# Where TensorE asks for a PSUM bank: at the stage whose operand the bank's reader makes, and between two masked products

### What is the reference?

```python
# x, adj: (128, 128, 256) and (128, 128, 128); nodemask: (128, 128)
x = layernorm(x + (adj @ (x @ W + b)) / adj.sum(-1, keepdims=True))          # layer 0

q, k = split(x @ Wqk); v = x @ Wv                                            # layer 1
w = inv_scale * mask * einsum('bid,bid->bi', q, adj @ (k * mask[..., None]))
x = layernorm(x + softmax(w, axis=1)[:, :, None] * v)

q, k, v = heads(x @ WqT + bq), heads(x @ WkT + bk), heads(x @ WvT + bv)      # layer 2, 8 heads of 32
s = einsum('bhqd,bhkd->bhqk', q, k) * SCALE * (adj + adj)[:, None]
x = layernorm(x + einsum('bhqk,bhkd->bhqd', softmax(s), v) @ WoT + bo)

H = (adj != 0); D = 1 / (H @ adj[:, 0]); Be = 1 / H.sum(axis=1)              # layer 3, Dh = 512
conv = lambda x, W, b: D * (H @ (Be * (H.T @ (x @ W.T)))) + b
h = layer_norm(relu(conv(x, W1, b1)), gamma, beta)
x = layernorm(x + conv(h, W2, b2) + x)
```

### What does the change do?

`early` leaves out the wait for a bank whose last owner is the stage that made an operand of the coming stage, for the same element; the coming stage's own `need` then waits for the same reader at its start. In ORDER those are h0.2 and h0.3 (owners ax.2, ax.3), cx.1 and cx.2 (owners pt.1, pt.2) and wo.3 (owner cx.3). Between two stages mp the slots are 0 and `room` lets nothing out, so that the wait for the bank of mp.3 stands between mp.2 and mp.3 and not ahead of mp.2. The orders and banks are the same.

```diff
+SOURCE = {"h0": "ax", "xg": "x1t", "v1": "x1t", "v2": "x2t", "cx": "pt", "wo": "cx", "h1": "tx", "y": "mn"}
...
                 for other, og, away in owners:
+                    if (other, og, away) == (SOURCE.get(stage), g, a):
+                        continue
                     later = ((s, 0 if s in per_group else og, away) for s in FOLLOWS.get(other, ()))
                     if not any(s in begun for s in later) and need(read[other], away, None if other in per_group else og):
                         yield
 
             def room(left, free=False):
 
-                if left < group["passes"] and left <= group["slots"] or free:
+                if left < group["passes"] and left <= group["slots"] or free and group["slots"]:
                     next(group["next"], None)
...
                         waits = early(other, og, away, turns[k + 1])
-                        group["slots"] = BANKS[other] + (other in ("at", "ax", "cx"))
+                        group["slots"] = 0 if stage == other == "mp" else BANKS[other] + (other in ("at", "ax", "cx"))
```

### Where does the old version spend its time?

The page is one execution under the profiler, slowest core; times in us unless marked ns, Lnnn a source line. Parts: engine busy times, 40 slices in busy tenths (PEclk is TensorE's granted clock), DMA queues, the critical chain, the costliest instruction groups (busy, mean ns, idle before and its releaser), DMA issues. The chain is left out here.

```text
span 1775.3 us, 51999 instructions
## 1 busy us (share of the span) xinstructions
PE 1739.4 (98%) x15358; PEld 1564.2 (88%) x15358; DVE 1463.3 (82%) x4038; ACT 1454.2 (82%) x4463; POOL 1386.3 (78%) x2825
## 2 busy tenths in 40 slices
PE   7999999999999999999999999999999999999997
PEld 6888888889888898888898888988888988989886
DVE  7888888888888888888888888888888888888886
ACT  5888788888878887888888788878888887888786
POOL 4777778787788777787877887777878778777776
PEclk9999999999999999999999999999999999999999
DMA  4111101111001111011110011110111100111000
GB/s 130 31 43 42 33 18 32 41 41 37 20 25 41 41 41 33 16 34 41 41 36 21 27 41 41 41 32 17 34 41 41 33 23 27 41 41 41 27 6 22
DMA packets 93590, 62.94 MB, mean 35 GB/s; under 512 B 8430, under 2 KB 92924, under 8 KB 93564
## 3 DMA queue, kind: packets, MB, share of 16 engines
q1 hardware_dynamic: 92748, 61.58, 11.6%
q10 hardware_dynamic: 816, 1.05, 0.2%
HBM read 45.82 MB, written 16.78 MB: 35 GB/s over the span
## 5 line engine op out<-in xcount | busy, mean ns | idle before, releaser
L779 ACT ACTIVATE z<-z,z_max 128x128 f32<-128x128 f32 x1024 | 399.3, 397 | 5.4 <-DVE z_max L1119 3.9
L880 POOL TENSOR_TENSOR ln_rs<-ln_ve,minus_half 128x1 f32<-128x1 f32 x640 | 353.2, 552 | 50.0
L878 POOL TENSOR_TENSOR ln_ve<-ln_mv,eps_col 128x1 f32<-128x1 f32 x640 | 122.8, 192 | 178.7 <-DVE ln_mv L1025 175.8
L883 POOL TENSOR_SCALAR ln_nm<-ln_mv,ln_rs 128x1 f32<-128x1 f32 x640 | 171.2, 268 | 110.1 <-POOL ln_rs L880 109.9
L900 POOL TENSOR_TENSOR z<-z,z_rcp 128x1024 f32<-128x1024 f32 x128 | 243.0, 1899 | 8.7 <-DVE z_rcp L1126 5.5
L510 PE MATMUL ps<-w2T,mnT 128*128 128x256 f32 x1536 | 208.6, 284 | 0.0
L510 PE MATMUL ps<-w1T,txT 128*128 128x512 f32 x768 | 205.1, 404 | 0.1
L779 ACT ACTIVATION_READ_ACCUMULATOR z<-z,z_max 128x1 f32 x1024 | 198.2, 194 | 0.0
L510 PEld LDWEIGHTS ps<-w2T,mnT 128*128 128x128 f32 x1536 | 187.8, 188 | 4.2 <-DVE mnT L1035 0.4
L1035 DVE TENSOR_TENSOR mnT<-ps,mnT 128x512 fp32r<-128x512 f32 x128 | 86.8, 678 | 112.1 <-ACT mnT L710 112.0
L1119 DVE TENSOR_REDUCE z_max<-z 128x4 f32<-128x512 f32 x256 | 170.0, 675 | 0.1
(11 more groups left out here) (154 smaller groups left out, 4928.9 us busy)
## 6 DMA issues: line engine op xcount, KB each, us to landing
x_in<-in_x_dram SPq DMA_DIRECT2D x128, 128.0 KB, 2.1
a_hold<-in_adj_dram SPq DMA_DIRECT2D x128, 128.0 KB, 2.2
out_dram<-y_out SPq DMA_DIRECT2D x128, 128.0 KB, 1.7
a_in<-in_adj_dram SPq DMA_DIRECT2D x128, 64.0 KB, 1.9
h<-in_L_gnn_W_dram SPq DMA_DIRECT2D x2, 512.0 KB, 7.3
x<-in_L_gnn_Wqk_dram ACTq DMA_DIRECT2D x1, 512.0 KB, 3.6
y_out<-in_L_gnn_W_dram ACTq DMA_DIRECT2D x1, 256.0 KB, 4.4
y_out<-in_L_gnn_Wv_dram ACTq DMA_DIRECT2D x1, 256.0 KB, 5.3
```

Source lines behind the costliest of these rows:

```text
L779: m = act.activation(z[:, g % 2, h, :], z[:, g % 2, h, :], ACT.Exp, bias=z_max[:, g % 2, h:h + 1], accum_out=z_sum[:, g % 2, h:h + 1])
L878: pool.tensor_tensor(ve[n][:, g:g + 1], mv[n][:, g, 1:2], (eps4_col if n == "ln4" else eps_col)[:, :], ALU.add).then_inc(eps_made[n], 1)
L880: pool.tensor_tensor(rs[n][:, g:g + 1], ve[n][:, g:g + 1], minus_half[:, :], ALU.pow).then_inc(root_made[n], 1)
L883: pool.tensor_scalar(nm[n][:, g:g + 1], mv[n][:, g, 0:1], rs[n][:, g:g + 1], -1.0, ALU.mult, ALU.mult).then_inc(shift_made[n], 1)
```

### How long did it take before?

| | before |
|---|---|
| median of 3 runs | 1778.93 us |
| time of the profiled execution | 1777.09 us |
| its span | 1775.3 us |
| granted TensorE clock | 0.999 of full speed |
| TensorE matmul (PE) busy | 1739.4 us, 98% |
| TensorE weight load (PEld) busy | 1564.2 us, 88% |
| VectorE (DVE) busy | 1463.3 us, 82% |
| ScalarE (ACT) busy | 1454.2 us, 82% |
| GpSimd (POOL) busy | 1386.3 us, 78% |

### What happened to the run time?

Run time went down by 1.2%.

The kernel after takes 1755.78 us, the median of 4 runs (1754.71 to 1758.44), beside 1778.37 us before (1777.76 to 1779.14): a ratio of 0.9875 with a 95% interval of 0.9858 to 0.9892, 22.6 us less.

The account below looks back on a forecast made before the run. TensorE, busy for 98% of the span, was taken to bound the kernel. Gains of 10 us and 5 to 6.6 us made 15 to 17 us, less 1 us for ScalarE's copies: 1764 us, range 1758 to 1773 us.

Parts of the forecast that it names:

- both recurring waits: On TensorE in every pass: 10.0 us before amx and 6.6 us before a masked product mp, asked early for the stage behind.
- What a change of its waits can give is the idle time between its instructions: On TensorE: changing its waits can win only its idle time, listed as 10.0 and 6.6 us for the two recurring waits.
- the first term: Before amx.2: the wait of 0.32 us for ScalarE's copy of pT vanishes, 31 x 0.32 = 10 us, perhaps more.
- The other stages show no wait that returns in each pass, so I give them nothing: At cx.1, h0.2, h0.3 and wo.3, which the skip also touches: no recurring wait, so no gain counted.
- The second term: At masked products mp.2 and mp.3: one product of 0.32 us covers the 0.18 us wait for z, winning 5 to 6.6 us.
- I take 1 us off for ScalarE's copies: On ScalarE: its copies then come later than TensorE wants them, which takes 1 us off the gain.
- The way to the slower side: At cx.2 and other moved requests: weight loads exposed after waits, 0.2 us each, five stages, 32 passes, 1790 us; slower 0.03.

### Why was the prediction right in direction and wrong in size?

The main cause of the gain is one true wait that TensorE paid in every pass on behalf of a later stage. The product amx.2 doesn't read pT, but it was held until ScalarE had copied pT of element 2, because the next stage takes the bank that this copy reads. With this one request alone left to the stage that reads pT, the kernel took 1758.67 us beside 1777.18 us, 18.5 us less, of the 22.6 us of the whole change (1755.78 us beside 1778.37 us).

- **That TensorE bounds the kernel and that both recurring waits belong to later stages: right.** Both entries, 10.0 and 6.6 us, left the passes of the loop. Waits at the same places on counts reached long before left the time at 1755.46 us, so it was the standing still that cost, not the wait instruction or its place.
- **"What a change of its waits can give is the idle time between its instructions": wrong, and the first term, "31 x 0.32 = 10 us, perhaps more", was mis-sized by it, the largest error.** That the wait of amx.2 would vanish was right. But 0.32 us is the gap between the listed end of the last matmul and the start of the next, and listed ends overlap the next start. By starts, x1t.2 to amx.2 was 0.70 us and is 0.22 us, amx.2 to cx.2 was 0.63 us and is 0.52 us: 0.59 us a pass, 18 us, and 18.5 us measured. The Trainium skill, in Perfetto Trace Analysis, section Tensor Engine Instruction (MATMUL, LD_WEIGHTS), says that the end shown for a TensorE instruction is estimated from its size and not observed. The trace agrees: a pair of transposes is listed with 0.38 us, and the next product starts 0.22 us after its start. The idle time of the weight loads before that product, 17.3 us, was much nearer to the truth than the 10.0 us of the matmuls.
- **"The other stages show no wait that returns in each pass, so I give them nothing": wrong.** cx.1 asked for the copy of pT of element 1 inside the score product sc0.3, and h0.2 asked for VectorE's axT inside cx.1. TensorE stood still at both, one after the other, hidden under the listed lengths of the matmuls; only the starts showed it. The pair of score products sc1.3 and sc0.3 took 0.88 us, three other pairs in the pass 0.67 us; cx.1 took 0.66 us, and 0.58 us after the change. With both requests left to their own stages the kernel took 1769.83 us beside 1777.75 us, 7.9 us less. With that of cx.1 alone it took 1778.16 us beside 1777.18 us: the time went into the wait right behind, and cx.1 took 0.86 us.
- **The second term, 5 to 6.6 us for the masked products, since one product hides a wait of 0.18 us: the number right, partly by luck.** With that wait alone moved the kernel took 1771.94 us beside 1777.18 us, 5.2 us less. By starts the wait was 0.35 us a pass, twice the listed 0.18 us, and only half of it went: mp.2 starts 0.35 us earlier, but mp.3 now starts 0.05 us after z is made, and mp.2 and mp.3 take 0.81 us together where they took 0.64 us. The two errors nearly cancel.
- **"I take 1 us off for ScalarE's copies": wrong engine and size.** The three parts are worth 18.5, 7.9 and 5.2 us alone, 31.6 us in sum, and the whole change 22.6 us. The missing 9 us are at the transpose wt, which reads wm from GpSimd. GpSimd works through probs, c3 in two halves of 1.90 and 2.39 us and wm without a gap, and in the kernel before wm ended 0.66 us before wt started. The three gains take 1.03 us a pass from TensorE's way there, which is more than that slack, so TensorE waits for wm and 0.34 us a pass goes back. With the second half of c3 cut to a quarter of its elements, and so the biases of three elements in four left out, that wait was gone and the kernel took 1744.49 us beside 1777.75 us, 33.3 us less.
- **The way to the slower side, weight loads exposed behind the moved waits at 0.2 us each for five stages: it didn't happen.** (Its own figures are 32 us, which with 15 us won give 1796 us and not 1790 us.) cx.2 starts 0.52 us after amx.2, and was 0.63 us behind it before; ScalarE's copy of pT ends at 872.88 us there, 0.06 us before cx.2 starts, so it comes just in time.

The errors pulled in opposite directions (8 us too little for amx.2, 8 us for cx.1 and h0.2 not seen, 8 us too little given back), and the sum of 1764 us came out 8 us too high. That it was no further off is luck.

### What carries over to other kernels?

Size a stall of TensorE by the distance from start to start, beside a place in the same pass that has the same stages without a stall; the idle time of the matmul rows was only a lower bound here, and a stall inside a stage was missing from the table altogether. A wait for a bank should stand in front of the stage that needs it anyway, unless it is sure to be fulfilled earlier. And when several waits of one engine are taken away, add the gains up along the way to each product that reads another engine's work, and compare them with the slack there: what goes beyond it is given back.

### What did the runs show of the hardware beyond this?

A wait on TensorE that was already fulfilled cost nothing that could be measured: two more of them a pass left 1755.46 us, beside 1755.78 us without them. A stall of TensorE could be invisible in its idle time: with 0.21 us lost among the eight small matmuls of two score products, no idle time was listed at them, and only their listed length rose, from 0.74 to 0.95 us. For judging how close TensorE is to its limit, the Trainium skill, in Perfetto Trace Analysis, section Identifying the Most-Contended Engine, calls the busy share of the matmuls a poor measure and names the share of peak arithmetic reached and the busy share of the weight loads instead. The profile here agrees so far: matmuls were busy for 98% of the span while 33 us of the time could still be taken out by waits and a shorter GpSimd operation. The same 15358 matmul instructions counted 1739.4 us of busy time before and 1721.9 us in that last kernel, so 17.5 us of what was won had been listed as busy. The weight loads stood at 88% before.
